# Two rows per turned block in the first and the last normalisation, and the experts' weighing shared by three engines

### What does this kernel compute?

```python
def _ln_c(v, eps=1e-06):
    m = jnp.mean(v, axis=-1, keepdims=True)
    s = jnp.var(v, axis=-1, keepdims=True)
    return (v - m) / jnp.sqrt(s + eps)

# attention, before everything else:
x = _layernorm(pair_rep, gamma, beta)       # of _ln_c(x)
pair_bias = x @ Wb                          # 64 x 4
# ... q, k, v, gate from x; softmax(k q + mask + pair_bias) v; gate; out projection

def _L1_ffn_ref(x, router_w, router_b, expert_w, expert_b):
    B, N, D, C, E, K = (8, 4096, 64, 64, 8, 2)
    router_probs = jax.nn.softmax(x @ router_w + router_b, axis=-1)
    top_p, top_i = jax.lax.top_k(router_probs, K)
    top_p = top_p / jnp.sum(top_p, axis=-1, keepdims=True)
    expert_out = jnp.einsum('bnd,edc->bnec', x, expert_w) + expert_b
    gathered = jnp.take_along_axis(expert_out, top_i[..., None], axis=2)
    return jnp.einsum('bnk,bnkc->bnc', top_p, gathered)

x = x + _L0_conv_ref(_ln_c(x), ...)         # attention
t = t + _L0_ffn_ref(_ln_t(t), ...)          # recurrence
x = x + _L1_conv_ref(_ln_c(x), ...)         # state space, both ways
t = t + _L1_ffn_ref(_ln_t(t), ...)          # experts
```

### What was edited?

In norm_stage, where a product is made (use is given), the output tile of a chunk has no zeroed second half any more: two neighbouring rows lie side by side in a block of 128, one matmul turns both, and a group of 512 columns holds eight rows. xT becomes 128 partitions by half the tokens, each turned group is evacuated once and whole, and the narrow matrix is laid out twice on the diagonal, so that one matmul makes the product of two rows. The router's bias comes from two matmuls ahead. The loads into xg are two transfers (rows_of_half), one of each half of the partitions. The steps of TensorE's pipeline there are unrolled.

In the experts the last three of the eight products are weighed by ScalarE, the first five by VectorE; GpSimd adds eight down to four and then to two for a group of four rows at once, and VectorE adds the last three terms for the group. The rings of hw hold four groups (sixteen rows), that of the banks eight, and the stores go to the SP queue.

```diff
@@ -40,6 +40,14 @@
         self.eng.wait_ge(self.sem, self.n)
 
 
+def rows_of_half(eng, dst, xT, g, landed):
+
+    for a in range(2):
+        eng.dma_start(dst.rearrange("d (p a q) -> d p a q", a=2, q=Q)[:, :, a, :],
+                      xT[a * D:(a + 1) * D, bass.ds(g * (GT // 2), GT // 2)].rearrange("d (p q) -> d p q", q=Q)
+                      ).then_inc(landed, 16)
+
+
 def row_of(ap):
     return ap.rearrange("(a n) -> a n", a=1)
 
...
@@ -101,13 +109,13 @@
     LAGS = 4 if use is not None else 3
     R = CR // halves
     NCH = S // CR
-    GPC = R // GR
+    GPC = 1 if use is not None else R // GR
     wide = 2 if twice else halves
     with ExitStack() as ctx:
         def sb(n, shape):
             return ctx.enter_context(nc.sbuf_tensor(name + n, shape, F32))
         cen = sb("_cen", [Q, RING, halves, R, D])
-        out = sb("_out", [Q, RING, R, 2, D])
+        out = sb("_out", [Q, RING, R if use is None else R // 2, 2, D])
         sq = sb("_sq", [Q, 2, CR, D])
         total, squares, std = sb("_sum", [Q, RING, CR]), sb("_squares", [Q, RING, CR]), sb("_std", [Q, RING, CR])
         add = sb("_add", [Q, 1])
...
@@ -124,15 +132,19 @@
         by_half = lambda t: t.rearrange("q (a r) -> q a r", a=halves)
         shaped = lambda t: t.rearrange("q (a r) d -> q a r d", a=halves)
 
-        def run(eng, step):
+        def run(eng, step, unrolled=False):
 
             def body(i, has):
                 for j in range(RING):
                     step(i, i * RING + j, j, has(j))
             body(0, lambda j: lambda lag: lag <= j)
             body(1, lambda j: lambda lag: lag <= RING + j)
-            with eng.Fori(2, NCH // RING) as i:
-                body(i, lambda j: lambda lag: True)
+            if unrolled:
+                for i in range(2, NCH // RING):
+                    body(i, lambda j: lambda lag: True)
+            else:
+                with eng.Fori(2, NCH // RING) as i:
+                    body(i, lambda j: lambda lag: True)
...
@@ -215,15 +227,15 @@
                     shape = [Q, R, wide, D]
                     rstd = std[:, b, :].rearrange("q (a r z) -> q r a z", a=halves, z=1).to_broadcast(shape)
                     src = cen[:, b, :, :, :].rearrange("q a r d -> q r a d")
-                    nc.gpsimd.tensor_tensor(out[:, b, :, 0:wide, :], src.to_broadcast(shape) if twice else src, rstd,
+                    dst = (out[:, b, :, 0:wide, :] if use is None else
+                           out[:, b, :, :, :].rearrange("q p a d -> q (p a) d").rearrange("q r (z d) -> q r z d", z=1))
+                    nc.gpsimd.tensor_tensor(dst, src.to_broadcast(shape) if twice else src, rstd,
                                             ALU.mult).then_inc(scaled, 1)
             nc.gpsimd.memset(add[:, :], var_add).then_inc(set_, 1)
-            if wide == 1:
-                nc.gpsimd.memset(out[:, :, :, 1, :], 0.0).then_inc(set_, 1)
             run(pool, step)
             if more_sets is not None:
...
@@ -246,28 +258,26 @@
                     for b in range(GPC):
                         g = (k - 4) * GPC + b
                         pe.wait_ge(taken, g + 1)
-                        use(g, (j * GPC + b) % RING)
-            if wide == 1:
-                pe.wait_ge(set_, 2)
+                        use(g)
             if before is not None:
                 before()
-            run(pe, step)
+            run(pe, step, use is not None)
 
 
...
-        xT = sb("at_xT", [D, T])
+        xT = sb("at_xT", [128, T // 2])
         xg = sb("at_xg", [128, 4, GT])
         wq, wk = sb("at_wq", [D, 128]), sb("at_wk", [D, 128])
         wvu = sb("at_wvu", [D + 1, 256])
-        wb = sb("at_wb", [128, HEADS])
+        wb = sb("at_wb", [128, 2 * HEADS])
...
-                sp.dma_start(gamma[:, :], col_of(A["gamma"])).then_inc(affine_loaded, 16)
-                sp.dma_start(beta[:, :], col_of(A["beta"])).then_inc(affine_loaded, 16)
-                sp.dma_start(wb[0:D, :], A["Wb"]).then_inc(affine_loaded, 16)
-                sp.wait_ge(affine_loaded, 48)
+                for a in range(2):
+                    half = slice(a * D, (a + 1) * D)
+                    sp.dma_start(gamma[half, :], col_of(A["gamma"])).then_inc(affine_loaded, 16)
+                    sp.dma_start(beta[half, :], col_of(A["beta"])).then_inc(affine_loaded, 16)
+                    sp.dma_start(wb[half, a * HEADS:(a + 1) * HEADS], A["Wb"]).then_inc(affine_loaded, 16)
+                sp.wait_ge(affine_loaded, 96)
...
-            def evacuate(g, ps, slot):
-
-                need(nc.scalar, paired, GR * (g - 3))
-                nc.scalar.activation(xg[0:D, slot, :], ps[0:D, :], ACT.Identity, bias=beta[:, :], scale=gamma[:, :])
-                return nc.scalar.activation(xT[:, bass.ds(g * GT, GT)], ps[0:D, :], ACT.Identity,
-                                            bias=beta[:, :], scale=gamma[:, :])
-
-            def pair(g, slot):
+            def evacuate(g, ps):
+                return nc.scalar.activation(xT[:, bass.ds(g * GT, GT)], ps, ACT.Identity, bias=beta[:, :],
+                                            scale=gamma[:, :])
+
+            def pair(g):
                 for j in range(GR):
-                    nc.tensor.matmul(pairs[:, bass.ds(g * GR + j, 1), :].rearrange("p a e -> p (a e)"),
-                                     lhsT=xg[:, slot, j * Q:(j + 1) * Q], rhs=wb[:, :],
+                    nc.tensor.matmul(pairs[:, bass.ds((g * GR + j) * 2, 2), :].rearrange("p a e -> p (a e)"),
+                                     lhsT=xT[:, bass.ds((g * GR + j) * Q, Q)], rhs=wb[:, :],
                                      start=True, stop=True).then_inc(paired, 1)
...
         def _(sp):
             def load(g, k):
                 need(sp, v_made, GR * (g - 1))
-                sp.dma_start(xg[0:D, k, :], xT[:, bass.ds(g * GT, GT)]).then_inc(g_loaded[k], 16)
+                rows_of_half(sp, xg[0:D, k, :], xT, g, g_loaded[k])
...
-        xT = sb("ex_xT", [D, T])
-        wr = sb("ex_wr", [D + 1, EXPERTS])
+        xT = sb("ex_xT", [128, T // 2])
+        wr = sb("ex_wr", [128, 2 * EXPERTS])
+        br, ones = sb("ex_br", [1, S // 2, EXPERTS]), sb("ex_one_row", [1, 128])
...
-        def evacuate(g, ps, slot):
-
-            need(nc.scalar, routed, GR * (g - SLOTS + 1))
-            nc.scalar.copy(xg[0:D, slot, :], ps[0:D, :])
-            return nc.scalar.copy(xT[0:D, bass.ds(g * GT, GT)], ps[0:D, :])
-
-        def route(g, slot):
+        def evacuate(g, ps):
+            return nc.scalar.copy(xT[:, bass.ds(g * GT, GT)], ps)
+
+        def route(g):
             for j in range(GR):
-                nc.tensor.matmul(routes[:, bass.ds(g * GR + j, 1), :].rearrange("p a e -> p (a e)"),
-                                 lhsT=xg[0:D + 1, slot, j * Q:(j + 1) * Q], rhs=wr[:, :],
-                                 start=True, stop=True).then_inc(routed, 1)
+                nc.tensor.matmul(routes[:, bass.ds((g * GR + j) * 2, 2), :].rearrange("p a e -> p (a e)"),
+                                 lhsT=xT[:, bass.ds((g * GR + j) * Q, Q)], rhs=wr[:, :],
+                                 start=False, stop=True, skip_group_check=True).then_inc(routed, 1)
 
         def router_there():
-            nc.tensor.wait_ge(ones_set, 1)
-            nc.tensor.wait_ge(weights_loaded, 32)
+            nc.tensor.wait_ge(ones_set, 3)
+            nc.tensor.wait_ge(weights_loaded, 48)
+            for a in range(2):
+                nc.tensor.matmul(routes[:, a * (S // 2):(a + 1) * (S // 2), :].rearrange("p a e -> p (a e)"),
+                                 lhsT=ones[:, :], rhs=br[:, :, :].rearrange("b a e -> b (a e)"), start=True,
+                                 stop=True, skip_group_check=True)
...
@@ -1858,27 +1864,43 @@
 
         with ExitStack() as ectx:
 
-            hw = ectx.enter_context(nc.sbuf_tensor("ee_hw", [Q, GR, 1 + EXPERTS, D], F32))
-            ps = ectx.enter_context(nc.psum_tensor("ee_ps", [Q, GR, EXPERTS, D], F32))
+            BY_ACT = 3
+            BANKS = 2 * GR
+            hw = ectx.enter_context(nc.sbuf_tensor("ee_hw", [Q, SLOTS, GR, 1 + EXPERTS, D], F32))
+            ps = ectx.enter_context(nc.psum_tensor("ee_ps", [Q, BANKS, EXPERTS, D], F32))
             sem = lambda n: c.sem("ee_" + n)
-            made, weighed, carried, halved, summed, stored = (
-                sem(n) for n in ("made", "weighed", "carried", "halved", "summed", "stored"))
+            made, scaled, weighed, carried, halved, quartered, summed, stored = (
+                sem(n) for n in ("made", "scaled", "weighed", "carried", "halved", "quartered", "summed", "stored"))
             loaded = [sem("loaded%d" % k) for k in range(SLOTS)]
             block = ectx.enter_context(nc.Block())
             ov = out.rearrange("b s q d -> q (b s) d")
+            EX_V = EXPERTS - BY_ACT
 
             @block.sync
             def _(sp):
-                loads(sp, made, loaded)
+                def load(g):
```

(132 more changed lines are left out.)

### What did one profiled run look like?

The page is one execution under the profiler, slowest core; times in us unless marked ns, Lnnn a source line. Parts: engine busy times, 40 slices in busy tenths (PEclk is TensorE's granted clock), DMA queues, the critical chain, the costliest instruction groups (busy, mean ns, idle before and its releaser), DMA issues. The chain is left out here.

```text
span 2794.8 us, 42347 instructions
## 1 busy us (share of the span) xinstructions
PE 2481.1 (89%) x11128; PEld 1226.3 (44%) x11128; DVE 2251.5 (81%) x2325; ACT 1783.2 (64%) x3902; POOL 1924.8 (69%) x1261
## 2 busy tenths in 40 slices
PE   7999999867469999999999999999999989988598
PEld 7666666534333344344344433333333333337322
DVE  4355555651649999999999999999999999995699
ACT  7687778743667787778788776566556656645221
POOL 4810000020349999999999999999999999994255
PEclk9799999969679999999999999999999999998799
DMA  3000000000246667666677667777777777760022
GB/s 64 11 10 9 9 9 9 5 1 0 63 142 228 227 225 225 220 233 224 223 226 231 219 241 249 235 249 229 237 243 231 242 238 243 237 206 11 21 53 47
DMA packets 172698, 421.10 MB, mean 151 GB/s; under 512 B 65126, under 2 KB 69707, under 8 KB 172620
## 3 DMA queue, kind: packets, MB, share of 16 engines
q1 hardware_dynamic: 154188, 411.80, 46.5%
q10 hardware_dynamic: 18432, 8.39, 1.2%
HBM read 387.62 MB, written 24.12 MB: 147 GB/s over the span
## 5 line engine op out<-in xcount | busy, mean ns | idle before, releaser
L1543 POOL TENSOR_TENSOR s_hc<-s_h,s_cc 128x1024 f32<-128x1024 f32 x512 | 1200.3, 2361 | 67.2 <-PE s_py L1306 42.0
L1306 PE MATMUL s_py<-s_hc,ident 128*128 128x512 f32 x2048 | 1015.9, 621 | 11.0 <-DVE s_yo L1588 10.7
L1625 DVE TENSOR_TENSOR_SCAN s_h<-s_dA,s_state,s_pu 128x1024 f32<-128x1024 f32 x330 | 770.4, 2342 | 29.6 <-PE s_pu L1284 6.2
L1306 PEld LDWEIGHTS s_py<-s_hc,ident 128*128 128x128 f32 x2048 | 362.5, 192 | 457.3 <-issue 420.3
L1459 ACT ACTIVATE s_dA<-s_dt,ss_A 128x1024 f32<-128x1024 f32 x352 | 401.7, 1142 | 9.1 <-ACT s_brow L1422 7.7
L1536 POOL TENSOR_TENSOR s_dbx<-s_dtx,s_bb 128x1024 f32<-128x1024 f32 x160 | 377.5, 2359 | 6.7 <-DMA s_bb<-rows_scratch 6.7
L1464 ACT ACTIVATE s_pu<-s_dt,ss_A 128x1024 f32<-128x1024 f32 x160 | 178.4, 1115 | 318.7 <-DVE s_h L1625 313.6
L1601 DVE TENSOR_TENSOR s_pu<-s_pu,s_dtx 128x1024 f32<-128x1024 f32 x288 | 349.6, 1214 | 27.6 <-PE s_pu L1293 27.5
L1625 DVE TENSOR_TENSOR_SCAN s_h<-s_pu,s_state,s_dbx 128x1024 f32<-128x1024 f32 x150 | 350.2, 2335 | 17.1 <-ACT s_pu L1464 17.0
L220 POOL MEMSET rn_n_add<- 128x1 f32 x1 | 0.1, 103 | 400.9 <-SPq L106 400.9
L1293 PE MATMUL s_pu<-s_bcs,ss_sel 48*128 48x512 bf16 x576 | 175.0, 384 | 93.3 <-DVE s_h L1625 93.2
(11 more groups left out here) (265 smaller groups left out, 3787.4 us busy)
## 6 DMA issues: line engine op xcount, KB each, us to landing
s_cc<-rows_scratch SPq DMA_DIRECT2D x512, 512.0 KB, 4.6
s_bb<-rows_scratch SPq DMA_DIRECT2D x160, 512.0 KB, 5.0
s_n<-n_scratch SPq DMA_DIRECT2D x64, 258.0 KB, 5.6
y_scratch<-s_yo SPq DMA_DIRECT2D x16, 512.0 KB, 5.4
s_yf<-y_scratch SPq DMA_DIRECT2D x16, 512.0 KB, 6.6
x_tok<-in_x_dram SPq DMA_DIRECT2D x16, 256.0 KB, 4.6
at_xg<-at_xT SPq DMA_DIRECT2D x32, 128.0 KB, 2.2
n_scratch<-ss_turned SPq DMA_DIRECT2D x32, 128.0 KB, 2.4
```

The source lines that it names most:

```text
L1306: ins = nc.tensor.matmul(p_y[:, hf], lhsT=c.ident[:, :], rhs=hc[:, s % RING, hf], start=(s == 0), stop=(s == U - 1))
L1543: nc.gpsimd.tensor_tensor(hc[:, s % RING, :], h[:, s % RING, :], cc[:, s % C_RING, :], ALU.mult).then_inc(read, 1)
L1625: nc.vector.tensor_tensor_scan(out=flow(h[:, s % RING, :]), data0=flow(decays), data1=flow(inputs), initial=begun, op0=ALU.mult, op1=ALU.a ...
```

### How fast was the old version?

| what | us |
|---|---|
| time, median of 3 runs | 2799.96 (2798.96 to 2802.9) |
| time of the profiled execution | 2796.6 |
| span of the profile | 2794.8 |
| TensorE busy in the span | 2481.1 (89%) |
| VectorE busy | 2251.5 (81%) |
| GpSimd busy | 1924.8 (69%) |
| ScalarE busy | 1783.2 (64%) |

### What happened to the run time?

New time over old: 0.9738, so faster.

The kernel takes 2724.59 us after the change (median of 4 runs, 2723.02 to 2727.2) against 2799.46 us before: the ratio is 0.9738, with a 95% interval of 0.9725 to 0.9752. The profiled span went from 2794.8 to 2722.6 us, 72.2 us less.

| stretch | before, us | after, us | difference |
|---|---|---|---|
| start to the copy of the pair bias (first normalisation) | 76.9 | 66.1 | -10.8 |
| from there to the recurrence | 472.2 | 475.2 | +3.0 |
| recurrence and state space | 1987.6 | 1984.4 | -3.2 |
| last normalisation, up to the choice of experts | 67.0 | 39.9 | -27.1 |
| choice, up to the first load of the experts | 27.1 | 27.1 | 0.0 |

A forecast was written before the change was run, and what follows sets the result against it. TensorE was taken to bound both normalisations and VectorE the experts before the change, then VectorE and GpSimd respectively. The forecast was 2800 - 26 - 25 - 28 = 2721 us, range 2702 to 2744 us.

The forecast's parts named there:

- the sum of 26, 25 and 28 us: Savings forecast for the first normalisation, last normalisation and experts, in that order, taken from 2800 us to give 2721 us.
- TensorE sets the pace in both normalisations before the change: Both normalisations: 256 turning and 256 small product matmuls fill TensorE, 0.12 us each in the first; the change halves both kinds.
- The last normalisation gets 25 us shorter, paced by VectorE at 2.0 us a chunk: Last normalisation: sixteen chunks take 32 us plus 3 us lag, ending at 2578 us instead of 2603.4 us, saving 25 us.
- The first normalisation gets 26 us shorter in the same way: First normalisation: VectorE sets the pace at 2.0 us a chunk, ending at 52 us instead of 78.4 us, saving 26 us.
- VectorE's and ScalarE's shares shrink, and GpSimd becomes the slowest in the experts, at 3.8 us a group: Experts: VectorE falls from 1.155 to 0.71 us a row, ScalarE needs 3.3 us a group, GpSimd 3.8 us.
- The gain of 28 us: Experts: saving counted after longer fill and drain and shorter waits.
- 1.155 us: Experts before the change: VectorE's time for a row, busy all of 20 us with 35 instructions.
- 148 less 122 us: Experts: 32 groups take 122 us at GpSimd's pace instead of 148 us before.
- ScalarE's share of the weighing as part of what relieves VectorE: Experts: VectorE keeps 320 of 512 elements of the weighing; ScalarE gets twelve passes of 0.24 us a group.
- Deeper rings and whole groups shorten the waits: Experts: rings of sixteen rows shorten waits, whole groups lengthen fill and drain; no separate size, within the 28 us saved.
- The loads in smaller pieces stay hidden: Attention: transfers in smaller pieces stay hidden behind 14 us of work per group, so no term in the sum.

### Why was the prediction right, and where it was not?

The main cause of the measured outcome is that two engines were relieved of work where they set the pace. VectorE in the experts: its sum over a group of four rows went from 4 x 0.60 us to 1.03 us, since GpSimd adds five terms down to three, and the stretch went from 164.0 to 129.9 us; with that addition and ScalarE's share of the weighing given back to VectorE it took 161.4 us. TensorE in the normalisations: half the matmuls, 27.1 us less in the last one and 10.8 us in the first. These three are 72.0 of the 72.2 us between the spans (+3.0 and -3.2 us in between nearly cancel). I predicted 2721 us, and 2724.59 us were measured; that the sum of 26, 25 and 28 us came so near is in part luck, as a term that was 15.2 us too large stood beside two that were 2.1 and 6.1 us too small.

- *TensorE sets the pace in both normalisations before the change.* It was busy without a gap from 20 to 76 us and from 2560 to 2600 us, so the stages could not end sooner without relief for it. But the change also cuts ScalarE's evacuations from 64 to 16 in each. In the last normalisation ScalarE waited 13.6 us for TensorE and was no rival; in the first it waited 2.3 us in all and was nearly as full, and no run parts the two.
- *The last normalisation gets 25 us shorter, paced by VectorE at 2.0 us a chunk.* Right: 27.1 us, and the 16 sums of VectorE start from 2525.7 to 2555.2 us, 1.97 us a chunk.
- *The first normalisation gets 26 us shorter in the same way.* Wrong, it got 10.8 us shorter, and this is the step that failed. I priced TensorE's remaining work at the full clock that the kernel before had up to 74 us. There a full backlog had kept it busy from soon after its first turning on; now it follows VectorE, waited 1.25 us, and 0.2 us later ran at half clock. At that clock the 16 instructions of a chunk take 3.4 us (the distance of the evacuations) instead of 1.8 us, so that TensorE, not VectorE, set the end. With six useless matmuls in that pause the clock stayed at full in the profiled execution, the stage ended 14.0 us sooner, at 52.1 us, where I had forecast 52 us, and the kernel took 2713.32 us. Another 1.8 us went to a later first sum (11.0 against 9.2 us), behind three more small loads that I hadn't counted. I had also read the end of the stage before as 78.4 us: the products ended at 76.2 us, and the matmuls up to 78.4 us come after the copy of the pair bias, so the saving was at most 25 us by my own reckoning. The Trainium skill says in "TensorE: Matmul & The Clock Gate", section "HAM oscillation — how this bites in real kernels", that waits between groups of matmuls can put the array back to half clock. This trace agrees in kind, though the waits in the page's example are about 3 to 5 us long and the one here was 1.25 us.
- *VectorE's and ScalarE's shares shrink, and GpSimd becomes the slowest in the experts, at 3.8 us a group.* The engine was right, and the size nearly: 3.66 us. The gain of 28 us was mis-sized (34.1 us), as 128 rows before took 1.21 us each (127 rows in the 153.9 us from the first weighing to the last) and not 1.155 us, a number that I took from a count of 35 instructions in 20 us, which by itself gives 1.14 us. 148 less 122 us are 26 us, too, and for the other 2 us I gave no reason. By the measured paces 128 rows took 155.1 us before and 117.1 us after, 38.0 us less; some 4 us of it went to the longer filling by whole groups, as GpSimd's first addition began 9.3 us behind the first load and VectorE's first weighing 4.5 us behind it before. The Trainium skill, "GPSIMD Engine Reference", section 3.1, gives about 2.6 cycles an element for such an addition of two inputs, an estimate of 2.2 ns at the 1.2 GHz that it reckons with. This trace agrees: the two additions here, 2.35 and 1.27 us for 1024 and 512 elements, differ by 2.1 ns an element.
- *ScalarE's share of the weighing as part of what relieves VectorE.* With it taken out, the experts went from 129.9 to 130.7 us. Alone, without GpSimd's second addition, it was worth 22.3 us (161.4 to 139.1 us), the second addition alone 30.7 us, both 31.5 us. Either takes VectorE most of the way down to the next bound, so the two do not add up.
- *Deeper rings and whole groups shorten the waits.* With the eight banks and the moved stores they are worth 164.0 - 161.4 = 2.6 us of the 34.1 us (3.6 us against the old loops behind the new normalisations, 165.0 us).
- *The loads in smaller pieces stay hidden.* Right: the attention took 3.0 us longer, but that is the clock. After the copy of the pair bias it stayed at 0.50 for 33.8 us against 28.0 us before, and half of the 5.8 us more is 2.9 us. In the kernel with the pause filled it stayed there for 27.3 us, and the stretch is 472.3 us, that of before (472.2 us), with the same loads.

What stays open: whether the pause alone lets the clock fall, and which sort does. In the four other kernels whose first normalisation is the same TensorE made the same wait, 0.73 to 1.26 us long, and the clock fell between 34.4 us, still in the wait, and 40.7 us. In the one of them that has the experts' loops of before, the clock held for 6.1 us behind the wait, nearly all of them full work, and fell 0.1 us after another of only 0.17 us (stretches of 1 us: length, busy time and count of PE, PEld, DVE, ACT, POOL, then granted clock, DMA share, GB/s):

```profile
33.00:34.00 1.00, 0.59 (x6) 0.50 (x5) 1.00 (x3) 0.65 (x2) 0.83 (x1) 1.00 0.00 0
34.00:35.00 1.00, 0.42 (x3) 0.42 (x4) 1.00 (x4) 1.00 (x3) 0.53 (x1) 1.00 0.00 0
...
39.00:40.00 1.00, 1.00 (x12) 1.00 (x11) 1.00 (x2) 0.53 (x2) 1.00 (x1) 1.00 0.00 0
40.00:41.00 1.00, 0.83 (x6) 0.74 (x6) 1.00 (x4) 1.00 (x3) 0.49 (x1) 0.83 0.00 0
```

Single executions of three of them were 9 to 13 us below their medians. In two the mean granted clock fits a fall that did not happen (2708.65 us at 0.943 against 0.939, 2719.67 us at 0.945 against 0.936 to 0.937); in the third it was hardly above the others (2744.96 us at 0.945 against 0.943 to 0.944). No profile shows which stage it was.

### What carries over to other kernels?

Taking work from the engine that sets the pace can cost it its clock, where that engine is TensorE: price its new work at half clock as well, and look in the granted clock of each stretch for what it did ahead of a fall; 1.4 us of useless matmuls in the one long wait were worth 14.0 us here. Where two relieving measures act on the same engine, find the next bound first (here GpSimd's 3.66 us a group): a first measure that gets below it takes the gain, and the second adds almost nothing (here 30.7 us and 0.8 us). Take an instruction's cost from the distance between starts, not from its duration, where records overlap.

### What did the hardware show that I had not expected?

Of the two strided sums measured, the one with more terms is dearer per element: three terms for 256 results took 1.03 us for 768 elements (1.34 ns each), five terms 2.39 us for 1280 (1.87 ns each), the same rate as the 0.60 us for 320 elements row by row. Why was not tried. The Trainium skill, "VectorE: DVE Perf Modes", section "Rules for kernel authors", calls tensor_reduce the slowest of VectorE's operations and advises to consider restructuring it; the runs agree, as the weighing cost 1.2 ns an element (four times 512 elements in 2.47 us).

The clock also fell without an idle TensorE. In the kernel before it did so at about 74.2 us, in the middle of 48 narrow product instructions in a row (four columns each, from 69.9 to 76.2 us), when the turning matmuls had ended; by stretches of 1 us (columns as in the stretches above):

```profile
73.00:74.00 1.00, 1.00 (x11) 1.00 (x10) 0.00 (x0) 0.71 (x2) 0.00 (x0) 1.00 0.00 0
74.00:75.00 1.00, 1.00 (x7) 1.00 (x7) 0.00 (x0) 0.00 (x0) 0.00 (x0) 0.58 0.00 0
```

And in the kernel after it stayed at 0.50 from 35 us to almost 100 us although TensorE was busy without a gap from 36 to 64 us, while the last normalisation, with the same kinds of matmuls, went from 0.50 up to 1.00 at about 2537 us. What makes the difference was not tried.
